# Leaving out waits that another wait on the same engine already covers, in a two-layer hypergraph convolution with layer norms

## The edit

Calls of ScalarE and VectorE get an argument `waited`; where it is true, the waits on operands are left out, since an earlier call on the same engine has waited for the same values or later ones. 44 calls of these two engines are given `waited=True`. The functions of TensorE get the argument too, but none of its calls uses it; there, the waits for the cut weights are left to the first graph (`if n == 0`). Three more waits are dropped in `scale_z`, `scale_y` and `relu`. The order of the calls is as before. `LAST_SUMMED` is empty, so the branches that ask for it do nothing; a few small tiles and semaphores that are not used come or go.

```diff
-            def scale_edges(n, e):
-                act.wait_ge(ht_made[e], n + 1)
-                act.wait_ge(be_made[n][e], 1)
+            def scale_edges(n, e, waited=False):
+
+                if not waited:
+                    act.wait_ge(be_made[n][e], 1)
...
                 if n >= RING:
                     act.wait_ge(blocks_made[b], n - RING + 1)
-                    if (n - RING, b) in SQUARED:
-                        act.wait_ge(squares_made, squared_so_far(n - RING))
-                    else:
+                    if (n - RING, b) not in SQUARED:
                         act.wait_ge(bnh_made[b], bn_so_far(n - RING, b))
...
-            scale_edges(0, 1)
+            scale_edges(0, 1, waited=True)
...
-            def make_h(n, e):
-                dve.wait_ge(first_adj_loaded[e] if n == 0 else adj_loaded[n], 16)
+            def make_h(n, e, waited=False):
+                if not waited:
+                    dve.wait_ge(first_adj_loaded[e] if n == 0 else adj_loaded[n], 16)
...
-            def clamp_degrees(n):
-                for b in range(B):
+            def clamp_degrees(n, waited=False):
+                for b in range(0 if waited else B):
                     dve.wait_ge(shi_made[b], n + 1)
...
-            def scale_z(n, b):
-
-                dve.wait_ge(b1_made, 16)
+            def scale_z(n, b, waited=False):
+
+                if not waited:
+                    dve.wait_ge(b1_made, 16)
                 dve.wait_ge(dn_made, n + 1)
                 if n >= RING:
-                    dve.wait_ge(relu_made[b], n - RING + 1)
                     if (n - RING, b) in SQUARED:
                         dve.wait_ge(squares_made, squared_so_far(n - RING))
                 dve.wait_ge(z_done[b], n + 1)
...
-                dve.wait_ge(rstdh_made, n + 1)
-                dve.wait_ge(beta_kept, 1)
+            def scale_y(n, b, waited=False):
+
+                if not waited:
+                    dve.wait_ge(rstdh_made, n + 1)
+                if n == 0 and not waited:
+                    dve.wait_ge(beta_kept, 1)
...
-            def add_up(n, b):
-                dve.wait_ge(skip_made, n + 1)
-                if n in Y_SCALED_AT_CUT:
+            def add_up(n, b, waited=False):
+                if not waited:
+                    dve.wait_ge(skip_made, n + 1)
+                if n in Y_SCALED_AT_CUT and not waited:
                     dve.wait_ge(beta_added, 1)
                 dve.wait_ge(o_done[b], n + 1)
...
             make_h(1, 0)
-            make_h(1, 1)
+            make_h(1, 1, waited=True)
             invert_counts(1)
-            clamp_degrees(0)
+            clamp_degrees(0, waited=True)
...
-            add_up(3, 0)
+            add_up(3, 0, waited=True)
...
-            def hidden_hi(n, b, first=False, last=False):
-                for d in range(B):
-                    pe.wait_ge(w1hi_made[d], 1)
-                pe.wait_ge(ahi_made[n], 1)
+            def hidden_hi(n, b, first=False, last=False, waited=False):
+                if n == 0 and not waited:
+                    for d in range(B):
+                        pe.wait_ge(w1hi_made[d], 1)
+                if not waited:
+                    pe.wait_ge(ahi_made[n], 1)
                 hidden(n, b, a_hi, w1t_hi, first, last)
...
-            def project_hi(n, b, first=False, last=False):
-                pe.wait_ge(ghi_made, B)
-                pe.wait_ge(thi_made[b], n + 1)
+            def project_hi(n, b, first=False, last=False, waited=False):
+                if n == 0 and not waited:
+                    pe.wait_ge(ghi_made, B)
+                if not waited:
+                    pe.wait_ge(thi_made[b], n + 1)
                 project(n, b, t_hi, g_hi, first, last)
```

More of the change, by code:

```diff
@@ L30, in hypergraph_kernel @@
     EDGES_APART = (0,)
+    LAST_SUMMED = set()
+    OUT_ROOTS = set()
     TURNED_BY_SP = (4, 4, 2, 2)
@@ L117, in hypergraph_kernel @@
         std_o = sb("std_o", [P, B])
+        out_sum = sb("out_sum", [P, B])
+        minus_last_mean = sb("minus_last_mean", [P, B])
+        last_sq = sb("last_sq", [P, B])
         beta_scale = sb("beta_scale", [P, B])
         beta_term = sb("beta_term", [P, B, D])
-        spare_w1 = sb("spare_w1", [P, B])
         s_ps = ps("s_ps", [P, B, DH])
@@ L204, in hypergraph_kernel @@
         minus_mean_made = sem("minus_mean_made")
-        last_varo_made = pair("last_varo_made")
         last_std_made = pair("last_std_made")
+        last_squares_made = pair("last_squares_made")
         rstdo_made = sem("rstdo_made")
@@ L480, in halve_affine, with weigh_gain @@
                 act.activation(half_affine[:], affine, ACT.Copy, scale=HALF).then_inc(affine_halved, 1)
-            def weigh_gain(h):
-                act.wait_ge(w2_loaded, 16)
-                act.wait_ge(affine_halved, 1)
+            def weigh_gain(h, waited=False):
+                if not waited:
+                    act.wait_ge(w2_loaded, 16)
+                    act.wait_ge(affine_halved, 1)
                 act.activation(gain[:, h], w2t_in[:, h], ACT.Copy, scale=half_affine[:, 0, h:h + 1]).then_inc(gain_made, 1)
@@ L520, in last_root @@
             def last_root(b):
-                act.wait_ge(mvo_made[b], N)
-                act.activation(std_o[:, b:b + 1], mv_o[:, N - 1, b, 1:2], ACT.Sqrt,
-                               bias=out_eps[:, b:b + 1]).then_inc(last_std_made[b], 1)
+                if b in LAST_SUMMED:
+                    act.wait_ge(last_squares_made[b], 1)
+                    act.activation(std_o[:, b:b + 1], last_sq[:, b:b + 1], ACT.Sqrt, scale=1.0 / D,
+                                   bias=out_eps[:, b:b + 1]).then_inc(last_std_made[b], 1)
+                else:
+                    act.wait_ge(mvo_made[b], N)
+                    act.activation(std_o[:, b:b + 1], mv_o[:, N - 1, b, 1:2], ACT.Sqrt,
+                                   bias=out_eps[:, b:b + 1]).then_inc(last_std_made[b], 1)
             def cut_a(n):
@@ L558, in hidden_squares, with cut_t @@
                                accum_out=mv_h[:, n, 1, 1:2]).then_inc(squares_made, 1)
-            def cut_t(n, b):
-                act.wait_ge(turn_landed[n], 16 * QB)
+            def cut_t(n, b, waited=False):
+                if not waited:
+                    act.wait_ge(turn_landed[n], 16 * QB)
                 if n >= RING:
@@ L568, in cut_y, with out_minus_mean, normalise_out @@
                 act.activation(y_hi[:, n, b], y_tile(n, b), ACT.Copy).then_inc(yhi_made[b], 1)
-            def out_minus_mean(n):
-                for b in range(B):
+            def out_minus_mean(n, waited=False):
+                for b in range(0 if waited else B):
                     act.wait_ge(mvo_made[b], n + 1)
                 act.activation(minus_mean_o[:, n], mv_o[:, n, :, 0], ACT.Copy, scale=-1.0).then_inc(minus_mean_made, 1)
-            def normalise_out(n, b):
-                act.wait_ge(shift_made, n + 1)
+            def normalise_out(n, b, waited=False):
+                if not waited:
+                    act.wait_ge(shift_made, n + 1)
                 act.activation(res[:, n, b], res[:, n, b], ACT.Identity, bias=shift_o[:, n, b:b + 1],
@@ L597, in _ @@
             cut_factor(1)
-            scale_edges(1, 0)
+            scale_edges(1, 0, waited=True)
             scale_edges_lo(1, 1)
@@ L605, in _ @@
             cut_factor(2)
-            scale_edges(2, 0)
+            scale_edges(2, 0, waited=True)
             cut_x(2)
@@ L609, in _ @@
             relu(0, 1)
-            scale_edges_lo(2, 1)
+            scale_edges_lo(2, 1, waited=True)
             halve_affine()
@@ L618, in _ @@
             cut_s(2, 1)
-            weigh_gain(2)
+            weigh_gain(2, waited=True)
             cut_factor(3)
[L621 to L624, removed]
+            scale_edges(3, 1, waited=True)
+            weigh_gain(3, waited=True)
+            weigh_gain(1, waited=True)
+            scale_edges(3, 0, waited=True)
             scale_edges_lo(3, 1)
-            scale_edges_lo(3, 0)
+            scale_edges_lo(3, 0, waited=True)
             relu(1, 0)
@@ L639, in _ @@
             cut_g(1)
-            cut_t(0, 1)
+            cut_t(0, 1, waited=True)
             cut_a(3)
@@ L646, in _ @@
             hidden_squares(1)
-            cut_t(1, 1)
+            cut_t(1, 1, waited=True)
             turn(2)
@@ L655, in _ @@
             cut_y(1, 1)
-            cut_t(2, 0)
+            cut_t(2, 0, waited=True)
             turn(3)
@@ L662, in _ @@
             out_minus_mean(0)
-            cut_t(3, 0)
+            cut_t(3, 0, waited=True)
             cut_y(2, 0)
@@ L667, in _ @@
             normalise_out(0, 0)
-            normalise_out(0, 1)
+            normalise_out(0, 1, waited=True)
             scaled_cut_y(3, 1)
@@ L671, in _ @@
             normalise_out(1, 1)
-            normalise_out(1, 0)
+            normalise_out(1, 0, waited=True)
             out_minus_mean(2)
@@ L676, in _ @@
             last_root(0)
-            normalise_out(2, 1)
```

(189 more changed lines are left out.)

12 lines of the change are left out of this document (5 added, 7 removed).

## What the kernel has to compute

```python
def hypergraph_conv(x, adj, W, b):
    H = (adj != 0).astype(x.dtype)
    w = adj.reshape(N, -1)[:, :C]
    xw = jnp.einsum('ncd,hd->nch', x, W)
    Dn = jnp.einsum('nce,ne->nc', H, w)
    Dn = jnp.where(Dn > 0, 1.0 / Dn, 0.0)
    Be = H.sum(axis=1)
    Be = jnp.where(Be > 0, 1.0 / Be, 0.0)
    m = Be[:, :, None] * jnp.einsum('nce,nch->neh', H, xw)
    out = Dn[:, :, None] * jnp.einsum('nce,neh->nch', H, m)
    return out + b

h = jax.nn.relu(hypergraph_conv(x, adj, W1, b1))   # 256 -> 512 features
h = layer_norm(h, gamma, beta)
y = hypergraph_conv(h, adj, W2, b2)                # 512 -> 256 features
x = _layernorm(x + (y + x), axis=-1)
```

## Baseline

| | |
|---|---|
| median of 3 runs | 55.23 us (55.17 to 55.23) |
| profiled execution: its own time | 55.36 us |
| profiled execution: span, slowest core | 53.6 us (cores 53.0 to 53.6) |
| TensorE busy | 46.3 us (86%), 300 matmuls |
| VectorE busy | 42.7 us (80%), 130 instructions |
| GpSimd busy | 37.6 us (70%), 62 instructions |
| ScalarE busy | 37.1 us (69%), 97 instructions |
| TensorE's share of the chain that ended last | 81% |

### One profiled run, no edit

The page is one execution under the profiler, slowest core; times in us unless marked ns, Lnnn a source line. Parts: engine busy times, 40 slices in busy tenths (PEclk is TensorE's granted clock), DMA queues, the critical chain, the costliest instruction groups (busy, mean ns, idle before and its releaser), DMA issues.

```text
span 53.6 us, 1164 instructions; the slowest of 8 cores (53.0 to 53.6 us)
## 1 busy us (share of the span) xinstructions
PE 46.3 (86%) x300; PEld 42.3 (79%) x300; DVE 42.7 (80%) x130; ACT 37.1 (69%) x97; POOL 37.6 (70%) x62
## 2 busy tenths in 40 slices
PE   2999999799999999999999999999999999960000
PEld 2997989687997889888997989999999999840000
DVE  0019258999999999999999969999997976969700
ACT  1906856986989999999999909991537619653700
POOL 5003190999831799999999998899978999971000
PEclk9999999999999999999999999999999999999965
DMA  0499699999710048500870059100770000505082
GB/s 0 149 293 96 156 330 317 361 343 290 274 37 12 6 67 197 135 0 15 159 215 3 0 106 272 25 0 0 171 220 6 0 0 0 196 0 196 10 313 69
DMA packets 5045, 6.75 MB, mean 126 GB/s; under 512 B 560, under 2 KB 3248, under 8 KB 5040
## 3 DMA queue, kind: packets, MB, share of 16 engines
q1 hardware_dynamic: 4176, 5.90, 39.8%
q10 hardware_dynamic: 864, 0.79, 4.5%
HBM read 3.54 MB, written 1.05 MB: 86 GB/s over the span
## 4 chain that ended last, share of the span: by engine, by line
PE 81%; DVE 7%; ACT 3%; issue 2%; POOL 0%; DVEq 0%; POOLq 0%
PE s_ps L964 27%; PE z_ps L964 21%; PE y_ps L964 11%; PE a_ps L964 8%; PE a_ps L970 8%; PE o_ps L964 5%; DVE skip L794 2%; DVE HT L684 1%; ACT skip L577 1%; ACT std_o L523 1%; PE o_ps L1045 1%; PE y_ps L1049 1%; DVE S_lo L726 1%; DVE skip L807 1%; ACT S_hi L498 1%
## 5 line engine op out<-in xcount | busy, mean ns | idle before, releaser
L359 POOL TENSOR_TENSOR t_lo<-turned,t_hi 128x512 fp32r<-128x512 f32 x8 | 10.4, 1298 | 0.2 <-ACT t_hi L564 0.2
L309 POOL TENSOR_TENSOR x_lo<-x_in,x_hi 128x512 fp32r<-128x512 f32 x4 | 5.2, 1290 | 1.4 <-ACT x_hi L468 1.4
L684 DVE TENSOR_SCALAR_CACHE_REDUCE HT<-adj_in 128x256 fp32r<-128x256 f32 x8 | 3.0, 413 | 3.8 <-DMA adj_in<-adj_t 3.8
L970 PE MATMUL a_ps<-ones 128*128 128x128 f32 x24 | 5.2, 391 | 1.0 <-POOL HTb_lo L383 1.0
L756 DVE SCALAR_TENSOR_TENSOR pre<-z_ps,dn,b_all 128x512 f32<-128x512 f32 x8 | 5.9, 745 | 0.1
L326 POOL TENSOR_TENSOR skip<-x_in,b_half 128x512 f32<-128x512 f32 x4 | 5.2, 1298 | 0.8 <-ACT b_half L472 0.8
L970 PEld LDWEIGHTS a_ps<-ones 128*128 128x128 f32 x24 | 4.8, 296 | 1.0 <-POOL HTb_lo L383 1.0
L764 DVE STREAM_TRANSPOSE blocks_turned<-hid 128x512 f32<-128x512 f32 x8 | 5.4, 693 | 0.0
L564 ACT ACTIVATE t_hi<-turned 128x512 fp32r<-128x512 f32 x8 | 5.0, 623 | 0.5 <-DMA turned<-blocks_turned 0.5
L964 PE MATMUL z_ps<-w1t_hi,a_hi 128*128 128x512 f32 x16 | 5.1, 417 | 0.0
L964 PE MATMUL z_ps<-w1t_lo,a_hi 128*128 128x512 f32 x16 | 4.7, 396 | 0.0
(11 more groups left out here) (122 smaller groups left out, 153.4 us busy)
## 6 DMA issues: line engine op xcount, KB each, us to landing
turned<-blocks_turned SPq DMA_DIRECT2D x12, 128.0 KB, 2.6
x_in<-x SPq DMA_DIRECT2D x4, 256.0 KB, 7.0
adj_in<-adj_t SPq DMA_DIRECT2D x3, 256.0 KB, 7.2
out<-skip SPq DMA_DIRECT2D x3, 256.0 KB, 2.2
w_affine<-w2t_gamma_beta SPq DMA_DIRECT2D x1, 516.0 KB, 8.4
w1t_in<-w1t SPq DMA_DIRECT2D x2, 256.0 KB, 5.9
turned<-blocks_turned ACTq DMA_DIRECT2D x4, 128.0 KB, 3.2
b_all<-b_b SPq DMA_DIRECT2D x1, 256.0 KB, 7.2
```

The lines of the kernel that those rows point to most:

```text
L309: pool.tensor_tensor(x_lo[:, n], x_in[:, n], read(x_hi[:, n]), ALU.subtract).then_inc(xlo_made, 1)
L359: pool.tensor_tensor(by_quarter(t_lo[:, n % RING, b]), by_feature(n, b), by_quarter(read(t_hi[:, n % RING, b])), ALU.subtract).then_inc(tl ...
L684: dve.tensor_scalar(HT[:, n, e], adj_in[:, n, e], 0.0, FEW, ALU.not_equal, ALU.add, accum_out=counts[:, n, e:e + 1]).then_inc(ht_made[e], 1)
L970: pe.matmul(a_ps[:, RING - 1, 0, 0:P], ones[:], ones[:], start=True, stop=True)
```

## On the chip

Run time stayed within half a per cent, down by 0.45%.

| | before | after |
|---|---|---|
| median | 55.25 us (54.85 to 55.47, 20 runs) | 54.95 us (54.67 to 55.26, 20 runs) |
| profiled execution: its own time | 55.36 us | 54.80 us |
| profiled execution: span, slowest core | 53.6 us | 53.0 us |
| instructions of the slowest core | 1164 | 1112 |

The changed kernel is faster by less than half a per cent: ratio 0.9955, 95% interval 0.9935 to 0.9975, or about 0.25 us (0.14 to 0.36).

A forecast was written before the change was run, and what follows sets the result against it. TensorE was taken to bound the kernel from 10.0 to 47.5 us, with no gain there or at the end; only the front counted: 55.23 - 0.10 = 55.13 us, 8 times in 10 between 54.90 and 55.35.

The forecast's parts named there:

- TensorE bounds the kernel from 10 to 47.5 us: Full stretch, 10.0 to 47.5 us: TensorE busy in 37.49 of 37.50 us, chain of waits on it almost throughout.
- The 48 waits that TensorE loses are worth nothing: Hidden and projection groups of n = 1 to 3: 116 to 120 ns per 256 columns in either shape, so 0.
- Each group keeps a wait on its newest operand: TensorE's hidden and projection groups of n = 1 to 3: all still wait on their newest operand; given nothing.
- What VectorE and ScalarE lose in the same stretch is worth nothing: TensorE's full stretch: the waits these two engines lose there lie behind TensorE, worth 0.
- Three waits in the front are worth 0.05 to 0.1 us: VectorE's chain ahead of the full stretch: make_h(1, 1) loses one wait, the clamp two; 0.05 to 0.1 us.
- two on ScalarE up to 0.05 us: ScalarE's product for edge 1 of the first graph, ahead of the first sums: two waits fewer, up to 0.05 us.
- Nothing at the end: VectorE's end: add_up(3, 0) loses two waits, but the statistics occupy the engine until it starts; 0.
- The other side, a stall of 0.2 us: TensorE's full stretch: VectorE and ScalarE run ahead, collide with GpSimd and loads; 55.4 us; chance of slower 0.15.
- the front's term: Ahead of TensorE's full stretch: fewer waits on VectorE and ScalarE, 0.10 us taken off in the sum.
- the two terms of the stretch: 10.0 to 47.5 us: waits taken from TensorE, and those VectorE and ScalarE lose there; each given nothing.

## Looking back

### Why the direction was right and the size too small

The forecast was 0.10 us less, from 55.23 to 55.13 us. The changed kernel takes 0.9955 (0.9935 to 0.9975) of the time before, some 0.25 us less. The main cause is one call on TensorE: hidden_hi(1, 1), the first product of graph 1 with W1, waited for ScalarE's a_hi, and the waits for W1, long satisfied, stood behind that wait in the queue. With them the weight load began 0.22 us after a_hi ended, without them 0.05 us. TensorE's part of the change alone gave 0.9973 (0.9958 to 0.9989) and took 0.145 of the 0.26 us that its full stretch lost. Four more covered waits behind a_hi's made that gap 0.43 us. The same four ahead of it made 0.27 us, and with no wait removed but a_hi's put on the instruction it was 0.05 us, though the run time of that last program did not fall but rose by 1.5 to 1.7%, outside the cores' spans and for a cause that is not found.

- *TensorE bounds the kernel from 10 to 47.5 us.* Right: a core's span is its front, this stretch and an end that stays at some 6 us (5.8 to 6.2 us from the start of the last matmul in either kernel), so what the stretch loses the span loses.
- *The 48 waits that TensorE loses are worth nothing, since short and long matmuls take the same time for a column.* This step failed, and it cost most of the size: 0.145 us. The equal pace shows that the one or two wait instructions of a call cost nothing where their operands are there, which holds for nearly all 29 that went. It says nothing about a call whose operand is late, nor about more of them in a row: four ahead of one call held TensorE up by 0.13 us even where everything had landed. The chain before had the sign of it: four 512-column matmuls in 1.11 us where others take 0.93, 16.39 us into the span. TensorE counted as busy there all the same: the record of a 256-column matmul is 0.28 us long at a pace of 0.12 us, so it covers a gap of 0.16 us behind it.
- *Each group keeps a wait on its newest operand.* Right, and that is the point: what matters is whether that wait is the last one the engine meets.
- *What VectorE and ScalarE lose in the same stretch is worth nothing, as it lies behind TensorE.* It failed for a smaller term: alone, their part shortened the stretch by 0.07 us. VectorE's scale_z(3, 0), which scales the last graph's hidden layer, came 0.08 us sooner after the operation ahead of it, with it the turn of graph 3 and t_hi(3, 1), the operand for which project_g_lo(3, 1) waited. The time of that run, 0.9997 (0.9980 to 1.0013), is too coarse to show it. In the traces VectorE's 0.08 us are there on all eight cores; that TensorE gains 0.07 us by them is the likely reading and no more, as the same place varied by as much in a run in which VectorE kept its waits and a DMA landed 0.1 us sooner.
- *Three waits in the front are worth 0.05 to 0.1 us, and two on ScalarE up to 0.05 us.* The chain from make_h(1, 0) to dn went from 1.79 to 1.75 us: 0.04 us, at the lower edge, and on cores where the load of W1 lands last, as on the slowest core of the profile after, it is hidden. ScalarE's two brought nothing: the first product began 1.47 us after the first make_h in both kernels.
- *Nothing at the end.* Right: 3.13 us from the last matmul to VectorE's last end in both.
- *The other side, a stall of 0.2 us from a collision with GpSimd and the loads.* It didn't come; on the median core no matmul but those named moved by more than some 0.03 us, two neighbours that swap 0.09 us between them aside.

The forecast of 0.10 us was thus the front's term, which measured 0.04 us, at two and a half times its size, and the two terms of the stretch, 0.145 and 0.07 us, were set to zero. The sign came out right by the smallest of the three, and that the measured 54.95 us lies within the stated 54.90 to 55.35 us is owed to the width of that range. Alone the two terms of the stretch give 0.22 us, together 0.26 us in single profiles; the 0.04 us between is not explained and may be chance.

### What to carry to other kernels

Look at which wait the engine meets last. Where it is the one for the operand that comes last, the wait on the instruction itself, the load began 0.05 us after that operand; with two satisfied waits behind it, 0.22 us. In these programs the wait named first ends up on the instruction. Reordering alone is not shown to pay, though: the program that only reordered started the call early and still ran 1.5 to 1.7% longer, so measure the time and not the trace alone. Keep the row of wait instructions short, as four in one row cost 0.13 us also without a late operand. Dropping one or two covered waits of a call pays only where the engine really stands at that operand; look for a group on the bounding engine whose matmuls take longer for a column than their like, also when the engine counts as busy, and compare the end of the late operand with the start of the load that needs it. An engine off the bound, but whose results the bounding engine waits for even once, belongs to the search as well.

### What the runs showed of the hardware

- A wait instruction on TensorE shows 51 ns in the records where its semaphores are there, and the next one begins 0.106 us after it. The Trainium skill, page "Perfetto Trace Analysis", section "Sequencer-only Instruction (DRAIN, etc)", says that for such instructions the profile holds only the execution, not the wait or what follows. The trace agrees for a wait instruction with one semaphore, always 51 ns long, and not for one with two: six of those on core 0 of the kernel before are 0.23 to 0.91 us long, and each ends 0.03 to 0.04 us after the later of its two semaphores was raised. The measurement decides: such a record can hold a wait.
- Four wait instructions in a row ahead of one weight load put 0.25 us between two matmuls that are 0.12 us apart with two. With the late operand's wait behind them it was so on all eight cores, also on one where that operand had landed 0.4 us before.
- Where a weight load carries the last wait itself, it began 0.05 us after the record of ScalarE's operand ended; with two wait instructions in between, 0.22 us, and with four, 0.43 us.
- One program, with the same instructions as the kernel before and only its waits permuted, in two batches took about 1 us more beyond its slowest core's span than that kernel did (2.4 to 3.4 us in place of 1.75 to 1.85 us). I have no cause for it.
